# Ten attention units in another order, with eight identity products while the first loads are under way

## What was changed

ELU's clamp (`min(.,1) - 1`) goes from VectorE to GpSimd. Unit 9 (second layer of graph 1), its projection and its attention go ahead of the first feed-forward products, and its transposes use the same PSUM tiles as the other units. The reciprocal of unit 8 goes ahead of the end of graph 0's layer norm. Sixteen weight pieces in place of twelve are split ahead of the steps, and each of the first four steps splits two, where it was 4, 3, 3 and 2. One projection goes ahead of the destination terms, and eight products of the identity with itself open TensorE's program. Graph 1's key row goes into the last of the first products of step 0. The core of the diff:

```diff
-        STEP_PIECES = (range(12, 16), range(16, 19), range(19, 22), range(22, 24))
         def late_pieces(q):
-            return STEP_PIECES[q] if q < len(STEP_PIECES) else ()
+            return range(min(EARLY + 2 * q, PIECES), min(EARLY + 2 * q + 2, PIECES))
...
+            def elu_low(g):
+                pool.wait_ge(s_eluexp, g + 1)
+                nc.gpsimd.tensor_scalar(elu_t[:, g % 2, :], elu_t[:, g % 2, :], 1.0, -1.0, ALU.min, ALU.add)\
+                    .then_inc(s_elum, 1)
...  GpSimd's order
+            elu_low(5)
+            split_lo(range(8, 10))
             normalise(6)
             gat_inverse_deviation(0)
             normalise(7)
-            split_lo(range(8, 12))
+            elu_low(6)
+            split_lo(range(10, 12))
+            elu_low(7)
+            add_bias(1)
             inverse_deviation(0, first_half, q_var1, 1, q_rstd1)
             inverse_deviation(0, second_half, q_var1, 2, q_rstd1)
+            split_lo(range(12, EARLY))
             gat_inverse_deviation(1)
...  VectorE: elu(g)
-                nc.vector.tensor_scalar(elu_t[:, h % 2, :], elu_t[:, h % 2, :], 1.0, -1.0, ALU.min, ALU.add)\
-                    .then_inc(s_elum, 1)
...  VectorE's order
             invert(7)
-            keep_first_turned(7)
+            keep_vector_turned(7)
             norm(0)
+            invert(8)
             norm_end(0)
+            elu(6)
+            keep_vector_turned(8)
             gat_first_terms(0)
...
-            invert(8)
-            elu(6)
-            keep_first_turned(8)
             prepare(0)
             elu(7)
             make_mask(3, range(2, NB))
             clear_diagonal(3)
+            masked(9)
+            shifts(9)
...  after the attention of step 0
-            masked(9)
-            shifts(9)
             invert(9)
-            keep_first_turned(9)
             norm(1)
...  ScalarE's order
             bends(0)
+            elu_exp(7)
             exps(0)
-            elu_exp(7)
+            for i in range(NB):
+                keep_xl2(1, i)
             keep_turned(0)
...
+            split_hi(range(12, EARLY))
+            keep_h(0, 1)
...  TensorE
+            def warm_up():
+                pe.wait_ge(setup_done, 5)
+                for _ in range(8):
+                    nc.tensor.matmul(gat_ps_turn[:, 0, 0:P], ident[:], ident[:], start=True, stop=True)
...
+            warm_up()
             first_vectors()
             row_terms(0)
+            project(0, 0)
             pe.wait_ge(s_zero, 4)
             destination_terms(0)
...
+            project_two(1, range(NB))
             turn_weights(0, range(0, 2))
+            row_two(1)
             turn_weights(0, range(2, NB))
             attend(0)
-            project_two(1, range(0, 2))
+            weights_two(1, range(0, 2))
             turn_n(0, 0)
-            project_two(1, range(2, NB))
+            weights_two(1, range(2, NB))
+            attend_two(1)
             turn_n(0, 1)
-            row_two(1)
-            for f in range(2):
-                for c in range(2):
-                    first_product(0, c, (f,))
-            first_product(0, 2)
-            weights_two(1)
-            attend_two(1)
```

More of the change, by code:

```diff
@@ L245, in row_of, with turned @@
             return ps_two[:, 0] if k == UNIT_OF_TWO[1] else ps_row[:, k % 2]
-        def turned(k, j):
-            return ps_agg[:, j % 2] if k == UNIT_OF_TWO[1] else gat_ps_turn[:, j % 2]
+        def turned(j):
+            return gat_ps_turn[:, j % 2]
         def ff_bank(c):
@@ L356, in graph_kernel, with vector_tiles @@
         SMALL, VECTORS = 4, 6
+        def vector_tiles(k):
+            return {UNIT_OF_TWO[0]: (0, 2), UNIT_OF_TWO[1]: ()}.get(k, (0,))
         def wait_turned(engine, k, j):
-            if j == 0:
-                engine.wait_ge(s_wtT0, k + 1)
+            by_vector = sum(len(vector_tiles(n)) for n in range(k))
+            if j in vector_tiles(k):
+                engine.wait_ge(s_wtT0, by_vector + vector_tiles(k).index(j) + 1)
             else:
-                engine.wait_ge(s_wtT, (NB - 1) * k + j)
+                engine.wait_ge(s_wtT, NB * k - by_vector + len([n for n in range(j + 1) if n not in vector_tiles(k)]))
         def wait_turned_read(engine, k, j):
@@ L435, in _ @@
             broadcast(att_w.rearrange("p l j d -> p (l j d)"), t["attn_w"][1:L].rearrange("l d -> (l d)"), q_const)
+            load_weights(range(STAGES, STAGES + NB))
             load_adj(3, range(0, 2))
-            load_weights(range(STAGES, 12))
+            load_weights(range(STAGES + NB, EARLY))
             load_adj(3, range(2, NB))
-            load_weights(range(12, PIECES))
+            load_weights(range(EARLY, PIECES))
             for b in range(B):
@@ L513, in _ @@
             normalise(1)
+            elu_low(0)
             pool.wait_ge(s_const, 16 * N_CONST)
@@ L517, in _ @@
             normalise(2)
+            elu_low(1)
             split_lo(range(0, 2))
             normalise(3)
+            elu_low(2)
             split_lo(range(2, 4))
             normalise(4)
+            elu_low(3)
             split_lo(range(4, 6))
             normalise(5)
+            elu_low(4)
             split_lo(range(6, 8))
-            add_bias(1)
+            elu_low(5)
+            split_lo(range(8, 10))
             normalise(6)
@@ L646, in invert, with keep_vector_turned @@
                 nc.vector.reciprocal(gat_inv[:, k % 3, :], gat_total[:, k % 3, :]).then_inc(s_inv, 1)
[L648 to L651, removed]
+            def keep_vector_turned(k, j=0):
+                dve.wait_ge(s_turn, NB * k + j + 1)
+                wait_turned_read(dve, k, j)
+                nc.vector.tensor_copy(wtT[:, j, :], turned(j)).then_inc(s_wtT0, 1)
             def elu(g):
                 b, h = divmod(g, HEADS)
-                dve.wait_ge(s_eluexp, g + 1)
                 if b:
@@ L888, in _ @@
             masked(2, range(0, 2))
-            keep_first_turned(0)
+            keep_vector_turned(0)
             masked(2, range(2, NB))
@@ L896, in _ @@
             invert(1)
+            masked(3, range(0, 2))
+            keep_vector_turned(1)
             elu(0)
-            masked(3, range(0, 2))
-            keep_first_turned(1)
             masked(3, range(2, NB))
@@ L907, in _ @@
             invert(2)
-            elu(1)
             masked(4, range(0, 2))
@@ L911, in _ @@
             keep_destination(1)
-            keep_first_turned(2)
+            keep_vector_turned(2)
+            elu(1)
             masked(4, range(2, NB))
@@ L918, in _ @@
             invert(3)
+            masked(5, range(0, 2))
+            keep_vector_turned(3)
             elu(2)
-            masked(5, range(0, 2))
-            keep_first_turned(3)
             masked(5, range(2, NB))
@@ L927, in _ @@
             invert(4)
+            keep_vector_turned(4)
             elu(3)
-            keep_first_turned(4)
             make_mask(2, range(2, NB))
@@ L935, in _ @@
             invert(5)
+            keep_vector_turned(5)
             elu(4)
-            keep_first_turned(5)
             masked(6)
@@ L944, in _ @@
             invert(6)
+            keep_vector_turned(6)
+            keep_vector_turned(6, 2)
             elu(5)
-            keep_first_turned(6)
             masked(8)
@@ L1068, in gat_keep_turned @@
                 wait_turned_read(act, k, j)
-                nc.scalar.copy(wtT[:, j, :], turned(k, j)).then_inc(s_wtT, 1)
+                nc.scalar.copy(wtT[:, j, :], turned(j)).then_inc(s_wtT, 1)
             def exps_and_turned(k):
@@ L1074, in exps_and_turned @@
                     exponent(k, i)
-                    if i + 1 < NB:
+                    if i + 1 < NB and i + 1 not in vector_tiles(k - 1):
                         gat_keep_turned(k - 1, i + 1)
@@ L1129, in _ @@
             keep_row_parts(0)
-            bend(0)
             keep_xl(0, 0)
             keep_xl(0, 1)
+            bend(0)
             for i in range(NB):
@@ L1180, in _ @@
             elu_exp(4)
+            gat_keep_turned(5, 1)
             split_hi(range(6, 8))
@@ L1183, in _ @@
             keep_xl2(0, 3)
-            gat_keep_turned(5, 1)
             gat_keep_turned(5, 2)
@@ L1192, in _ @@
             elu_exp(5)
+            gat_keep_turned(6, 1)
+            gat_keep_turned(6, 3)
             bend(7)
-            exps_and_turned(7)
+            for i in range(NB):
+                exponent(7, i)
+            split_hi(range(8, 10))
             bend(8)
@@ L1201, in _ @@
             elu_exp(6)
-            split_hi(range(8, 10))
+            split_hi(range(10, 12))
             gat_keep_turned(8, 1)
@@ L1205, in _ @@
             gat_keep_turned(8, 3)
-            split_hi(range(10, 12))
             bends(0)
+            elu_exp(7)
             exps(0)
-            elu_exp(7)
+            for i in range(NB):
+                keep_xl2(1, i)
             keep_turned(0)
[L1213 to L1218, removed]
             bend(9)
@@ L1221, in _ @@
```

(50 more changed lines are left out.)

## The program it belongs to

```python
def gat_layer(x, mask, W, a_src, a_dst, bias, concat):
    xl = (x @ W).reshape(B, N, H, F)
    e = leaky_relu(asrc[:, :, None, :] + adst[:, None, :, :], 0.2)
    attn = softmax(where(mask[..., None], e, NEG_INF), axis=1)
    out = einsum('bsdh,bshf->bdhf', attn, xl)      # concat (layer 1) or mean over heads (layer 2)
...
h = gat_layer(elu(gat_layer(x, ..., concat=True)), ..., concat=False)
x = layernorm(x + h)
for l in range(3):
    scores = leaky_relu(si[:, :, None] + sj[:, None, :] + attn_b[l])   # si, sj = x @ attn_w[l]
    agg = softmax(where(mask, scores, -inf)) @ x
    h = layernorm(x + agg) * g1 + beta1
    x = layernorm(h + gelu(h @ W1 + b1) @ W2 + b2) * g2 + beta2
x = layernorm(x_in + x)
```

## The kernel as it stood

| | before |
|---|---|
| median of 3 runs | 434.27 us (433.14 to 435.0) |
| profiled execution | 431.3 us, span of the slowest core 429.6 us |
| TensorE (PE) busy | 343.5 us, 80% |
| VectorE (DVE) busy | 259.6 us, 60% |
| ScalarE (ACT) busy | 225.4 us, 52% |
| GpSimd (POOL) busy | 194.5 us, 45% |

### One profiled run, no edit

How to read it: one execution, slowest core, us unless ns; L and a number is a source line. 1 busy time by engine, 2 the same in 40 slices (tenths; PEclk the granted TensorE clock), 3 DMA queues, 4 the chain that set the end, 5 groups by cost and what they waited for, 6 DMA issues and landing times.

```text
span 429.6 us, 5355 instructions; the slowest of 8 cores (425.3 to 429.6 us)
## 1 busy us (share of the span) xinstructions
PE 343.5 (80%) x1760; PEld 268.3 (62%) x1760; DVE 259.6 (60%) x712; ACT 225.4 (52%) x428; POOL 194.5 (45%) x184
## 2 busy tenths in 40 slices
PE   4879997964937698773998899689959898899990
PEld 3333444743715387652897697678858787698880
DVE  0735676674483246177389837772865189758476
ACT  1287799539443606632725870587048806842800
POOL 1024256430215110066039765576558547743972
PEclk9988998996877599987999999699969999999996
DMA  7549702400500100000000000200030000000011
GB/s 235 180 64 348 202 2 98 148 1 1 147 2 0 49 1 2 0 0 2 0 2 1 0 2 1 75 1 2 0 73 2 0 2 0 2 0 3 0 50 49
DMA packets 10571, 18.72 MB, mean 44 GB/s; under 512 B 1840, under 2 KB 3760, under 8 KB 10544
## 3 DMA queue, kind: packets, MB, share of 16 engines
q1 hardware_dynamic: 10544, 18.38, 14.2%
HBM read 17.33 MB, written 1.05 MB: 43 GB/s over the span
## 4 chain that ended last, share of the span: by engine, by line
PE 26%; DVE 23%; issue 21%; POOL 14%; ACT 12%; DMA 2%; DVEq 0%; POOLq 0%; SPq 0%; ACTq 0%
PE ps_c L1355 5%; POOL g_lo L483 4%; PE ps_a L1431 3%; ACT wt_a L1095 3%; POOL rstd_q L488 3%; DVE scrap L697 3%; PE ps_a L1323 3%; POOL x_state L497 2%; POOL x_state L494 2%; DVE h_lo L829 2%; PE ps_d L1333 2%; PE ps_d L1311 2%; DVE stats_q L782 2%; PE ps_b L1377 2%; PE ps_a L1438 2%
## 5 line engine op out<-in xcount | busy, mean ns | idle before, releaser
L483 POOL TENSOR_TENSOR g_lo<-elu_t,g_hi 128x512 fp32r<-128x512 f32 x48 | 62.7, 1326 | 13.5 <-ACT elu_t L1125 12.7
L488 POOL TENSOR_TENSOR rstd_q<-var_q,half 128x2 f32<-128x2 f32 (+1 forms) x27 | 19.3, 715 | 89.7 <-DVE var_q L789 89.5
L1455 PE MATMUL ps_d<-w_hi,g_hi 128*128 128x256 f32 x192 | 48.8, 291 | 5.4 <-ACT g_hi L1125 5.4
L1455 PE MATMUL ps_d<-w_lo,g_hi 128*128 128x256 f32 x192 | 47.3, 283 | 0.0
L1455 PEld LDWEIGHTS ps_d<-w_hi,g_hi 128*128 128x128 f32 x192 | 36.9, 192 | 6.5 <-ACT g_hi L1125 6.3
L1431 PE MATMUL ps_a<-h_hi,w_hi 128*128 128x256 f32 (+1 forms) x96 | 35.1, 372 | 6.9 <-ACT h_hi L1116 6.6
L463 POOL TENSOR_SCALAR wt_bc<-wt_bc,inv 128x512 f32<-128x512 f32 x24 | 16.6, 711 | 48.4 <-DVE inv L646 48.4
L1455 PEld LDWEIGHTS ps_d<-w_lo,g_hi 128*128 128x128 f32 x192 | 36.9, 192 | 0.2
L838 DVE TENSOR_TENSOR ps_d<-ps_d,x_state 128x512 f32<-128x512 f32 x12 | 8.3, 695 | 42.6 <-POOL x_state L497 36.4
L1431 PE MATMUL ps_a<-h_hi,w_lo 128*128 128x256 f32 (+1 forms) x96 | 33.6, 356 | 0.0
L1438 PE MATMUL ps_a<-h_lo,w_hi 128*128 128x256 f32 (+1 forms) x96 | 28.5, 370 | 5.3 <-DVE h_lo L829 5.2
(11 more groups left out here) (158 smaller groups left out, 883.5 us busy)
## 6 DMA issues: line engine op xcount, KB each, us to landing
w_stage<-in_ff_w SPq DMA_DIRECT2D x16, 256.0 KB, 6.6
w_stage<-in_adjT SPq DMA_DIRECT2D x8, 256.0 KB, 8.3
adj_in<-in_adj SPq DMA_DIRECT2D x8, 256.0 KB, 3.1
adj_in<-in_ff_w SPq DMA_DIRECT2D x8, 256.0 KB, 2.9
xT<-in_xT SPq DMA_DIRECT2D x2, 512.0 KB, 5.4
wg<-in_gat_w SPq DMA_DIRECT2D x2, 512.0 KB, 8.9
x<-in_x SPq DMA_DIRECT2D x2, 512.0 KB, 8.5
out<-x SPq DMA_DIRECT2D x4, 256.0 KB, 2.6
```

Source lines behind the costliest of these rows:

```text
L483: nc.gpsimd.tensor_tensor(g_lo[:, c, :], whole[:, c % 2, :], g_hi[:, c, :].bitcast(F32), ALU.subtract).then_inc(q_glo, 1)
L488: nc.gpsimd.tensor_tensor(rstd[:, which, cols], var[:, which, cols], half[:, cols], ALU.pow)\
L1455: nc.tensor.matmul(ps_y[:, i // 2, (i % 2) * D:(i % 2 + 1) * D], g_hi[:, c, i * P:(i + 1) * P], w2(w, layer(q), c), start=(c == 0 and w is ...
```

## A guess before measuring

Up to about 213 us TensorE often idles for other engines; in later steps it waits on weight-piece splits. Terms make 27 us, less 3 for new waits: 410 us, range 400 to 421.

## Measured

Faster: a run takes 3.8% less time than it did.

The changed kernel took 417.6 us (417.49 to 419.89, 4 runs), the kernel before 434.63 us beside it (433.14 to 435.96, 4 runs): a ratio of 0.9622 with a 95% interval of 0.9575 to 0.9668, 17.0 us less.

What follows compares the result with a forecast made beforehand.

Steps and rivals of the forecast that it cites:

- Two pieces in every step: Feed-forward steps: with two weight pieces each, TensorE no longer waits through ScalarE for a third piece's load; 9.2 us off.
- The reciprocal of unit 8 ahead of the layer norm's end: Attention units: unit 8's reciprocal goes ahead of most of graph 0's layer norm, shortening an 8.5 us wait; 6 us off.
- Unit 9 ahead of the first products: First feed-forward step: attending unit 9 before it cuts TensorE's 7.0 us wait for graph 1's terms; 5 us off.
- ELU's clamp on GpSimd: Attention units: moving one stretched ELU step off VectorE removes TensorE's 3.5 us wait behind VectorE's copy; 3 us off.
- Start and projections: Start and units: second projections in the exponentials' gap, earlier projections and the warm-up; another 4 us off.
- Three us given back for GpSimd's new work: Units: new waits from ELU steps and four more early splits on GpSimd, ahead of graph 1's inverse deviation; 3 us added.
- the way to a slower end: GpSimd's early splits, with VectorE stretched beside them, hold the last first product beyond all gains: about 438 us; slower 0.05.

## Afterwards

### Why the prediction was right, and where its sum was wrong

The forecast was 410 us from 400 to 421, and the kernel took 417.6 us against 434.6 before. The direction was right; the gain was 17 us where 24 were summed. Two terms, of 15 us together, hold; three, of 12 us together, gained nothing, and 3 us given back for new waits were not needed, so that the time lies within the range partly because misses of either sign offset each other. The main cause of the measured gain is the even share of weight pieces: with the four, three, three and two pieces put back into the steps, and the rest of the change kept, the kernel took about 428 us, so this part alone is worth 10 of the 17 us.

- **Two pieces in every step, forecast 9.2 us: right, and for the reason given,** which was that with three pieces and two buffers the third waits for a load, ScalarE for it, and TensorE for ScalarE. From the first sum of step 0 to that of step 3 the cores' median fell by 9.8 us, from 127.55 to 117.74; the two steps that had three pieces fell from 43.4 and 43.9 us to 39.0 (medians), and step 0, from four pieces to two, from 40.3 to 39.6. That it was the wait for the third piece's load, and not the work of splitting it, is shown: the kernel before, with three pieces still in those steps but memory of their own for the loads, took 424.4 to 425.3 us, and these steps came to 39.0 us as well.
- **The reciprocal of unit 8 ahead of the layer norm's end, forecast 6 us: right.** With VectorE's order there put back the kernel took 422.9 us, 5.3 us more, and the longest wait of TensorE for normalised weights was 8.5 us again. This order is the whole gain of the units: with it put back and all else kept, the first sum of step 0 came at 213.3 us, against 213.1 in the kernel before and 207.6 with the change whole. All the rest that was redone in the units gained nothing in sum.
- **Unit 9 ahead of the first products, forecast 5 us: the step that failed.** It was said that graph 1's terms had come late because unit 9 lay in the middle of step 0, where VectorE's work is stretched by GpSimd's. TensorE still waits 6.1 us for them (7.0 before). Unit 9's products do start 8.7 us earlier (167.2 against 175.9 us, medians), but graph 1's norm starts only 1.2 us earlier (178.5 against 179.7): VectorE's program has graph 0's scaling ahead of it, that needs a turn, and TensorE now makes this turn behind unit 9's products. VectorE idles for 9.06 us. With the turn ahead of the products the kernel took 413.9 us, so 3.7 us lay in the place of one call. The stretch beside GpSimd, which the move was to avoid, stayed for the most part: the norm's end takes 5.3 us beside GpSimd's low parts of the first products (5.2 before), and the eight terms behind it 6.9 us (9.6 before). With the turn first the norm's end fell to 1.4 us, but the terms then took 10.4, so that run's gain is the norm's earlier start. The Trainium skill, page SBUF — State Buffer, section Who interferes with whom, says that VectorE in its two-port modes or with two SBUF inputs and GpSimd exclude each other for whole instructions; by that rule the stretch is a wait for GpSimd, and the trace agrees, since one low part takes 1.3 us and each stretched piece of the norm's end 1.3 us as well. What unit 9's new place is worth by itself is not shown: no run put it back alone.
- **ELU's clamp on GpSimd, forecast 3 us: nothing.** I took the clamp as cheap on GpSimd; it takes 1.92 us there and took 0.41 us undisturbed on VectorE. The one stretched clamp of 3.65 us that I saw in the kernel before stood beside a split and a bias addition on GpSimd, and the change moves that addition anyway. With the clamp back on VectorE the kernel took 418.3 us, the same within the spread of the runs, and TensorE's wait behind VectorE's copy, 3.5 us at the longest in the kernel before, was 0.4 us: the clamp's engine is not what removed it.
- **Start and projections, forecast 4 us: nothing.** The first projection ends 2.9 us earlier, but unit 0 is normalised at 26.1 us (26.2 before), and without the identity products the kernel took 417.0 to 418.8 us. On the slowest core the row terms start only at 11.93 us, when the transposed x has come, and on three of eight cores the way from there to unit 0 became longer (18.1 to 19.8 us, 16.3 to 17.4 before): the projection, now ahead of the destination terms that unit 0 needs, waits 0.8 to 2.9 us there for its weights and takes 2.7 to 3.8 us. Graph 1's projection, moved into the gap of the exponentials, waits 5.3 us for ELU 7, whose clamp is 1.9 us of them. Behind this idle stretch the slowest core's granted clock was 0.50 from 144 to 148 us, the lower of its two levels (1.2 and 2.4 GHz), and 1.00 from 150 us on; the projection takes 9.7 us, where at 1.00 it took 7.3 before. So attention 0 starts 7.1 us later than before. A kernel with this projection behind attention 0 was not tried.
- **Three us given back for GpSimd's new work, and the way to a slower end: neither showed.** With the four early splits taken out of the units, the first sum of step 0 came no earlier. They run between 170.5 and 175.5 us, while GpSimd would wait for unit 9 in any case.

Worked out from the traces, 9.8 us in the steps up to step 3 and 5.4 us in the units make 15.3 of the 15.6 us by which the cores' median end came earlier. The slowest core's span fell by 13.9 us between the two profiled executions (429.6 to 415.7); the 17.0 us are the difference of the medians of all timed runs, and where the 3.1 us between the two lie the traces do not show: the profiled execution of the kernel before, 431.3 us, was quicker than all four that were timed.

### What to carry to other kernels

When the work per step is uneven and one step is longer, look whether its extra piece waits for a buffer: here an unrelated load held h through ScalarE's program order, and evening out the pieces or giving them memory of their own brought these steps to the same 39.0 us. When a stage is moved earlier on one engine, go through the program of every engine that must follow: the stage's next step is only as early as the last thing that stands ahead of it there, and a turn placed behind the moved stage cost 3.7 us. A wait that a reorder removes can be priced from its row in the trace (8.5 us of wait, 6 forecast, 5.3 measured); a gain counted at an earlier mark (a projection, a clamp) is worth nothing until the mark that ends the path moves.

### What the runs showed of the hardware that was not expected

GpSimd's tensor-by-scalar work on a 128x512 f32 tile takes 0.692 us with two multiplications (the median of 24) and 1.918 us with a minimum and an addition (the median of 8, 1.930 at most). Their scalars differ as well, one per partition and a constant against two constants, and no run separates the two. The Trainium skill, GPSIMD Engine Reference, section 3.1 (Elementwise — side-by-side cycle accounting), gives 769 ns for 512 elements in the best case; the multiplications are 10% under it here, and the 1.918 us are 2.5 times that. Sixteen small products of TensorE (the first vectors) took 3.57 to 3.58 us on every core of the kernel before. With eight identity products right ahead of them they took 1.8 to 2.2 us on five cores and still 3.4 to 3.6 us on three, in the same execution.
